# The max sweep of a graph network on 128 partitions, in pairs of blocks, with every fourth pair's rows looked up on TensorE

### What does this kernel compute?

```python
h = jnp.maximum(_layernorm(x, axis=-1), 0.0)
xi, xj = h[dst], h[src]
m = jnp.concatenate([xi, xj - xi], axis=-1)
e = jax.nn.relu(m @ W1.T + b1) @ W2.T + b2
agg = jax.ops.segment_max(e, dst, num_segments=3125)
x = x + jnp.where(jnp.isneginf(agg), 0.0, agg)
```

### Which lines change?

The last sweep gets a function of its own, `sweep_max`. It runs 101 steps, each on a pair of blocks and 128 partitions. Of every four pairs, three are gathered (eight indirect DMAs each) and the fourth is looked up on TensorE in five parts of 30 matmuls, which are put between the other work of four steps; VectorE makes the one-hot matrices in the same way. The destination's term is turned by plain matmuls against the identity, eight for a pair, since each half goes to its own partitions of one bank; the second weight stands twice on the diagonal of a 128x128 matrix. The node whose edges lie in both halves gets its start value and its maximum across the halves by a few operations of their own. In the middle of the sweep each scan has 128 partitions in place of 64.

```diff
@@ the set-up of weights and of the value that the second half starts from @@
+            for h in range(2):
+                last = pe.matmul(ps[4][h * D:(h + 1) * D, 4 * D:5 * D], w3b[:, :], ident[0:D, 0:D], start=True, stop=True)
...
+            for h in range(2):
+                half = slice(h * D, (h + 1) * D)
+                L.step(v, v.tensor_copy(w3d[half, half], ps[4][half, 4 * D:5 * D]))
...
+                for k in range(NK):
+                    last = pe.matmul(ps[0][D:2 * D, 0:1], rrows[:, k, 0:D], straddle[:, k:k + 1], start=k == 0, stop=k == NK - 1)
...
@@ the call @@
-        sweep("max", tab_d, A["src_it"])
+        sweep_max(tab_d, A["src_pair"], rn, 4, spare_pieces)
...
@@ the last block: the node whose edges lie in both halves @@
+                seam_rows(v)
+                L.step(v, v.tensor_scalar(straddle[:, :], straddle[:, :], 1.0, BIG, ALU.subtract, ALU.mult))
+                L.step(v, v.tensor_tensor(seam_part, seam_part, bcast(straddle[:, :], D), ALU.add))
                 for j in ALL:
                     sl = slots(j)
                     ends_gathered(v, j, False)
+                    L.step(v, v.tensor_tensor(gn[:, sl, :], gn[:, sl, :], seam_part[:, sl, :], ALU.max))
...
+                load_seam(sp)
                 store_groups(sp, out, xn)
@@ new: the sweep @@
+        cap2 = cap_d[0:NBP * BLK].rearrange("(h b e) -> b h e", h=2, e=BLK)
+        spread2 = spread_d[0:NBP * BLK, :].rearrange("(h b p c) f -> b p h (c f)", h=2, p=128, c=CPB)
+        EX2 = PC[:, 0:1824].rearrange("p (s h w) -> p s h w", s=3, h=2)
+        caps = PC[:, 1824:3360].bitcast(BF16).rearrange("p (s e) -> p s e", e=BLK)
+        held2 = PC[:, 3360:4384].rearrange("p (s e) -> p s e", e=BLK)
+        sums = PC[:, 4384:5920].rearrange("p (s e) -> p s e", e=BLK)
+        held_init = small[D:2 * D, 7, 8:9]
+        def sweep_max(table, idx_dram, look, every, pieces):
+            per, full = BODY, 16 * 2 * CPB
+            is_look = lambda u: u % every == every - 1
+            fetched = [u for u in range(per) if not is_look(u)]
+            slot = lambda u: fetched.index(u % per)
+            n_look = per // every
+            made = {2: (0, 1), 3: (2,), 0: (3,), 1: (4,)}
+            used = {2: (0,), 3: (1,), 0: (2,), 1: (3, 4)}
+            def group(s, i, l, c, per_look):
+                return i * (n_look * per_look) + (sent[s.num] + l * per_look + c + 1)
+            def parts_at(plan, i, u, left, do):
+                away = {2: 5, 3: 4, 0: 3, 1: 2}[u % every]
+                if left >= away:
+                    j = u + away
+                    for c in plan[u % every]:
+                        do(i + j // per, j % per, c)
+            with nc.Block() as block:
+                @block.sync
+                def _(sp):
+                    def body(i, u, left):
...
+                        gated(sp, scanned, through(scanned, i, u + 1 - FLAGS))
+                        for tile, rows_ in ((hold, hold2), (caps, cap2)):
+                            sp.dma_start(tile[:, u % FLAGS, :], rows_[i * per + u].unsqueeze(1).to_broadcast([2, D, BLK])
+                                         ).then_inc(flag_in[u % FLAGS], 16)
+                        gated(sp, heldt, through(heldt, i, u - 2))
+                        sp.dma_start(EX2[:, u % 3], spread2[i * per + u]).then_inc(spread_in[u % 3], 16)
+                    all_blocks(sp, body, count=HALF)
...
+                @block.gpsimd
+                def _(g):
+                    def body(i, u, left):
+                        if u % 2 == 0:
+                            s = idx_in[u // 2 % 3]
+                            gated(g, s, landed(s, i, u, 6))
+                        if is_look(u):
+                            return
+                        gated(g, turned_, through(turned_, i, u + 1 - per))
+                        for c in range(CPB):
+                            for h in range(2):
+                                q = (u % 2 * 2 + h) * CPB + c
+                                g.indirect_dma_start(GP[:, slot(u), c, h, :], None, table,
+                                                     bass.IndirectOffsetOnAxis(ap=idx[:, u // 2 % 3, q:q + 1], axis=0)
+                                                     ).then_inc(gathered[slot(u)], 16)
+                    all_blocks(g, body, count=HALF)
+                @block.tensor
+                def _(pe):
+                    def turn_spread(i, u):
+                        s = spread_in[u % 3]
+                        wait_for(pe, s, landed(s, i, u, 3))
+                        gated(pe, held_up, through(held_up, i, u))
+                        for c in range(CPB):
+                            for h in range(2):
+                                last = pe.matmul(ps[3][h * D:(h + 1) * D, c:BLK:CPB], EX2[:, u % 3, h, c * RW:c * RW + D],
+                                                 ident[:, :], start=True, stop=True)
+                        last.then_inc(heldt, 1)
+                    def look_up(i, u, c):
+                        if c == 0:
+                            gated(pe, joined, through(joined, i, u + 1 - every))
+                        gated(pe, onehot_up, group(onehot_up, i, u // every, c, CHUNKS))
+                        for k in range(CHUNK):
+                            for t in range(3):
+                                for h in range(2):
+                                    last = pe.matmul(ps[5][h * D:(h + 1) * D, :], pieces[:, c * CHUNK + k, t, :],
+                                                     onehot[:, c % OHR, k, h * BLK:(h + 1) * BLK],
+                                                     start=c + k + t == 0, stop=c + k + t == CHUNKS + CHUNK)
+                        last.then_inc(turned_ if c == CHUNKS - 1 else looked, 1)
+                    def turn(i, u):
+                        gated(pe, joined, through(joined, i, u - 1))
+                        s = gathered[slot(u)]
+                        gated(pe, s, landed(s, i, u, per, full))
+                        for c in range(CPB):
+                            last = pe.transpose(ps[u % 2][:, c:BLK:CPB], GP[:, slot(u), c].rearrange("p h f -> p (h f)"), ident[:, :])
+                        last.then_inc(turned_, 1)
+                    def turn_back(i, u):
+                        wait_for(pe, scanned, through(scanned, i, u + 1))
+                        gated(pe, copied, through(copied, i, u - 1))
+                        for c in range(CPB):
+                            last = pe.transpose(ps[6 + u % 2][:, c * 128:(c + 1) * 128], run[:, u % 2, c:BLK:CPB], ident[:, :])
+                        last.then_inc(backt, 1)
+                    def body(i, u, left):
+                        wait_for(pe, relued, through(relued, i, u + 1))
+                        gated(pe, scanned, through(scanned, i, u))
+                        pe.matmul(ps[4][:, :], w3d[:, :], sums[:, u % 3, :], start=True, stop=True).then_inc(mixed, 1)
+                        if left > 1:
+                            turn_spread(i, u + 2)
+                            if not is_look(u + 2):
+                                turn(i, u + 2)
+                        if not first(i, u):
+                            turn_back(i, u - 1)
+                        parts_at(used, i, u, left, look_up)
+                        if not left:
+                            turn_back(i, u)
+                    for u in range(2):
+                        turn_spread(0, u)
+                        turn(0, u)
+                    pe.wait_ge(split_act, sent[split_act.num] + 3)
+                    for c in range(2):
+                        look_up(0, every - 1, c)
+                    all_blocks(pe, body, count=HALF)
+                @block.vector
+                def _(v):
+                    L = dve_line
+                    L.step(v, v.memset(run[:, :, :], -BIG))
+                    L.step(v, v.memset(held2, 0.0))
+                    L.step(v, v.tensor_copy(held2[D:2 * D, 1, BLK - 1:BLK], held_init))
...
+                    def match(i, u, c):
+                        l = u // every
+                        if c == 0:
+                            wait_for(v, src_in[l], landed(src_in[l], i, l, n_look, 16, n_look))
+                            wait_for(v, onehot_up, group(onehot_up, i, l - 1, CHUNKS - 1, CHUNKS))
+                            v.tensor_copy(src_ps, src_rows[l].bitcast(F32)).then_inc(src_up, 1)
+                            wait_for(v, src_up, group(src_up, i, l, 0, 1))
+                        if c == 1:
+                            wait_for(v, turned_, through(turned_, i, u + 1 - every))
+                        elif c != 2:
+                            lo, co = (l - 1, OHR) if c == 0 else (l, c - OHR)
+                            wait_for(v, looked, group(looked, i, lo, co, CHUNKS - 1))
+                        for k in range(CHUNK):
+                            n = c * CHUNK + k
```

(150 more changed lines are left out.)

9 lines of the change are left out of this document (2 added, 7 removed).

### What did one profiled run look like?

One profiled execution on the slowest core, in us unless ns is written; L12 is line 12 of the kernel. 1 busy time (PEld: TensorE's weight loads), 2 busy tenths in 40 slices (PEclk: granted clock), 3 DMA queues, 4 the chain that ended last, 5 costly groups with the idle time before them and its releaser, 6 DMA issues. The chain is left out here.

```text
span 6674.8 us, 93840 instructions
## 1 busy us (share of the span) xinstructions
PE 4703.3 (70%) x25732; PEld 2386.7 (36%) x25732; DVE 4144.2 (62%) x5449; ACT 1050.9 (16%) x2570; POOL 4156.6 (62%) x4319
## 2 busy tenths in 40 slices
PE   4686585777775767765767674667777364999996
PEld 2343242444443334333333342222222252333332
DVE  6888875677755666654666662444444686666665
ACT  0000001000012222222222221111111121222221
POOL 5566544777747756536756533777777136777776
PEclk9888786888867888886888885555555585555555
DMA  5454241444425444424544433545454393444443
GB/s 113 112 153 116 80 107 44 86 87 92 84 66 108 104 96 102 94 61 102 107 98 98 96 73 100 127 115 131 127 130 128 81 303 90 111 111 111 110 111 86
DMA packets 813392, 709.50 MB, mean 106 GB/s; under 512 B 327091, under 2 KB 708038, under 8 KB 809036
## 3 DMA queue, kind: packets, MB, share of 16 engines
q1 hardware_dynamic: 370760, 307.07, 17.7%
q0 software_dynamic: 163392, 179.39, 15.7%
q10 hardware_dynamic: 279092, 221.24, 10.2%
HBM read 458.15 MB, written 248.73 MB: 106 GB/s over the span
## 5 line engine op out<-in xcount | busy, mean ns | idle before, releaser
L1010 POOL DMA_INDIRECT G<-tab_d,idx x2368 | 2295.9, 970 | 1342.0 <-issue 767.7
L1102 DVE TENSOR_SCALAR work<-ps,node_no 125x1024 bf16<-125x1024 int16 x2700 | 1816.6, 740 | 791.1 <-PE ps L1029 788.6
L716 POOL DMA_INDIRECT G<-tab_d,idx x1616 | 1544.0, 955 | 520.3 <-issue 488.6
L1029 PE MATMUL ps<-work,PB 125*64 125x512 bf16 x11250 | 1328.0, 400 | 0.0
L1029 PEld LDWEIGHTS ps<-work,PB 125*64 125x64 bf16 x11250 | 649.9, 116 | 666.9 <-issue 142.8
L1163 ACT ACTIVATE O<-ps 128x512 f32<-128x512 f32 x404 | 241.3, 597 | 3020.8 <-PE ps L1065 2958.9
L813 DVE TENSOR_TENSOR work<-ps,work 76x512 f32<-76x512 f32 (+1 forms) x404 | 276.6, 685 | 624.0 <-PE ps L740 583.6
L1133 DVE TENSOR_TENSOR_SCAN run<-hold,run,ps 128x512 f32<-128x512 bf16 x404 | 513.6, 1271 | 234.0 <-PE ps L1039 198.7
L740 PE MATMUL ps<-ident,G 128*76 128x128 f32 (+1 forms) x1616 | 417.0, 413 | 330.8 <-DMA G<-tab_d,idx 256.2
L1065 PE MATMUL ps<-ident,run 128*128 128x128 f32 x1616 | 355.7, 357 | 406.6 <-DVE run L1133 397.5
L1029 PE MATMUL ps<-work,node_tiles 125*64 125x512 bf16 x4950 | 596.7, 407 | 0.0
(11 more groups left out here) (282 smaller groups left out, 3406.5 us busy)
## 6 DMA issues: line engine op xcount, KB each, us to landing
scan_d<-O ACTq DMA_DIRECT2D x505, 256.0 KB
G<-tab_d,idx POOLq DMA_INDIRECT x3984
work<-spread_d SPq DMA_DIRECT2D x404, 152.0 KB
hold<-hold_d SPq DMA_DIRECT2D x404, 128.0 KB
PC<-norm_d SPq DMA_DIRECT2D x68, 512.0 KB
spread_d<-PC ACTq DMA_DIRECT2D x28, 1152.0 KB
msg_d<-G ACTq DMA_DIRECT2D x202, 128.0 KB, 2.3
G<-msg_d SPq DMA_DIRECT2D x101, 256.0 KB, 7.6
```

What stands on the lines that cost most here:

```text
L716: g.indirect_dma_start(G[:, u, c, 0:width], None, table, bass.IndirectOffsetOnAxis(ap=idx[:, u // GRP, q:q + 1], axis=0)).then_inc(gathere ...
L1010: g.indirect_dma_start(GP[:, slot(u), c, h, :], None, table, bass.IndirectOffsetOnAxis(ap=idx[:, u // 2 % 3, q:q + 1], axis=0)).then_inc(g ...
L1029: last = pe.matmul(bank[h * D:(h + 1) * D, :], pieces[:, c * CHUNK + k, t, :], onehot[:, c % OHR, k, h * BLK:(h + 1) * BLK], start=c + k + ...
L1102: ins = v.tensor_scalar(onehot[:, c % OHR, k, :], src_ps.bitcast(I16), node_no[0:NP, n:n + 1], None, ALU.is_equal)
```

### How long did it take before?

| what | value |
|---|---|
| time, median of 3 runs | 6679.32 us (6674.94 to 6680.56) |
| profiled execution, own time | 6676.5 us |
| its span in the trace | 6674.8 us |
| TensorE matmul busy | 4703.3 us (70%) |
| VectorE busy | 4144.2 us (62%) |
| GpSimd busy | 4156.6 us (62%) |
| mean granted TensorE clock | 0.709 of full |
| TensorE's second-weight matmuls (L764), which only the last sweep has | in no window before 5620 us, in none after 6640 us |
| running maxima (L826), one for each block | 202 |

### What happened to the run time?

Run time went down by 1.4%.

The changed kernel takes 6585.44 us (median of 4 runs, 6580.54 to 6588.87) against 6679.94 us before (median of 4, 6674.94 to 6685.12): 0.9859 of the time, 95% interval 0.9847 to 0.9871, or 94.5 us less. The profiled execution took 6588.87 us, its span is 6587.2 us.

The account below looks back on a forecast made before the run. TensorE was to become the bound at 8.1 to 9.2 us a pair, taken as 8.9; 101 steps are 900 us, plus about 35 us, 935 against 1,025: 90 us saved, so 6588 us, range 6500 to 6710 us.

Parts of the forecast that it names:

- Four gathers hold a block to 4.98 us.: Last sweep before the change: GpSimd issues gathers at 1.25 us each and waits for nothing but issue; a pair costs 10.0 us.
- TensorE is just behind, 4.57 us a block.: Last sweep before the change: TensorE busy 642.27 of 700 us at a clock of 0.50, close behind GpSimd's gathers.
- Gathers 7.5 us a pair, VectorE 7.6 us.: Changed sweep: six gathers a pair on average, 7.5 us; VectorE with halved scans and add, one-hot matrices and a copy, 7.6 us.
- TensorE 8.1 to 9.2 us a pair at a clock of 0.85, and so the bound.: Changed sweep: lookups and turnings 5.7 us, second-weight matmul 1.15, plain turnings 1.2 to 2.3; little room over VectorE and GpSimd.
- 8.9 us a pair: Step time taken for the changed sweep from TensorE's 8.1 to 9.2 us with some waits; 101 steps are 900 us.
- its uneven parts cost some waits: Changed sweep: TensorE's uneven parts were expected to cost some waits, no separate size given, before 8.9 us was taken.
- a row that the prediction used for its prices: Earlier paired sweep: TensorE's lookups and turnings priced at 5.7 us a step, from 155.18 us in 200 at clock 0.85.
- 35 us for start, end and the seam between the halves: Changed last sweep: splitting the table, filling and draining the pipeline and the seam add about 35 us to 900 us.
- the stretch of 1,025 us: Last sweep before the change, from about 5615 to 6640 us; forecast to shrink to 935 us, 90 us saved.
- The way to the other side, a clock that lookups in short parts do not lift: Changed sweep: at 0.50 TensorE over 12 us a step, about 6,920 us; at 0.70 near 6,710; slower by over 0.2%: 0.17.
- Lookups in parts: Changed sweep: TensorE gets 37.5 lookup matmuls a step at 0.118 us, 4.4 us, in short parts between float32 work.

### Why was the prediction right?

The main cause of the gain is that GpSimd's issue of gathers, 1.25 us each, was the floor of the last sweep at 10.0 us a pair, and that a quarter of the gathers moved to TensorE. With all else changed and every pair gathered, the kernel took 6685.67 us, as before (ratio 1.0003, interval 0.9993 to 1.0013), and 481 gathers filled 600 us. What made the move pay is that TensorE and VectorE, relieved by working on 128 partitions, could take the lookups in parts beside their other work, and that TensorE got nearly its full clock: 0.93 in place of 0.50. That the width is needed for this is argued from the busy times (with every pair gathered TensorE is busy 265 us of 600 and VectorE 195, before they were busy 642 and 439 of 700); lookups in the sweep on 64 partitions were not run.

Point by point:

- *"Four gathers hold a block to 4.98 us."* Right. The kernel before with three gathers a block took 6562.73 us, 117 to 121 us less than before.
- *"TensorE is just behind, 4.57 us a block."* The order was right, the size was not: with the gathers relieved, TensorE, busy 600 of 600 us, needs 4.40 us a block. The 4.57 was busy time over blocks, taken where TensorE still stood idle at times. Added up by group, its matmul records take 4.8 us a block in both kernels; they lie over each other, and more so when no gap is between them.
- *Gathers 7.5 us a pair, VectorE 7.6 us.* Right within 0.4 us. VectorE's busy time is 492.17 us in a window of 600, 7.2 us for each pair of 8.82 us, and GpSimd waits for other engines at times.
- *TensorE 8.1 to 9.2 us a pair at a clock of 0.85, and so the bound.* This is the step that failed. TensorE's busy time is 518.08 of 600 us, 7.6 us a pair, 0.4 below even the low end of the sum, and TensorE is not the bound: it and VectorE wait for each other in turn.
- *8.9 us a pair.* Measured 8.82, but from other terms: 7.6 us of work and 1.2 us in which TensorE waits, once in four pairs, 4.8 us. The prediction names the waits ("its uneven parts cost some waits") but gives them no size; between its sum of 8.1 to 9.2 us and the 8.9 that it takes, they have 0.8 us at most and nothing at the upper end. In truth they are over an eighth of the time. Nor do the uneven parts make them alone, but also the place of the one-hot matrices in VectorE's order: with these put last, and the work the same, the kernel took 6521.24 us, 64 us less than the changed kernel. The sum had too much work and too little waiting, and the two cancelled each other. The sign was in a row that the prediction used for its prices: in the earlier sweep in pairs VectorE stood 54.7 of 200 us for lookup matmuls.
- *35 us for start, end and the seam between the halves, beside 101 steps.* Too low. By the traces the stretch of 1,025 us became 87.6 us shorter, some 937 us; 101 pairs of 8.82 us are 891 of them, and about 46 are left. The first second-weight matmul comes 29.5 us later than before, and 3.0 us are added at the end. These 11 us too few and the 9 us too many in the steps (900 for 891) cancelled as well.
- *The way to the other side, a clock that lookups in short parts do not lift.* It did not come about, and the reason behind it was wrong: the lookups are not needed to lift the clock. With no lookup in the sweep, and TensorE busy 265 us of 600, the clock was 0.69 on average; in the sweep before, on 64 partitions and with three gathers a block, widening one matmul lifted it from 0.50 to 0.97, and replacing two of the three groups of transposes by plain matmuls lifted it to 1.00. The changed sweep has both, 128x128 matmuls and plain turnings. Which of the two did more in it was not separated.
- *Lookups in parts.* The prediction took this as given. Between two kernels with the one-hot matrices last in VectorE's step it is worth 155 us: 6676.56 us with a lookup in one piece, 6521.24 in parts.

The prediction, 6588 us against 6585.44 us measured, has the cause right: a quarter of the gathers off GpSimd, which set the pace. Its closeness to 3 us is luck, since too much work stands against too little waiting, and too long a step against too short a start.

### What carries over to other kernels?

When one engine sets the floor, moving work off it pays until the next engine is reached: read that engine's pace as the distance from start to start when it is never idle, not as its busy time. Work that is handed to two engines in turns (one makes a buffer, the other uses it) wants to be spread evenly, and in each engine's order it belongs behind the short steps for which the other engine waits; here the first was worth 155 us and the second 64. A TensorE stage whose clock stays at half although it is busy is worth a trial with a wider matmul, or with plain matmuls against the identity in place of transposes.

### What did the runs show of the hardware?

**A busy TensorE at half clock.** Where float32 matmuls of 64 rows and 64 columns and transposes made up all of TensorE's work (the sweep before, with three gathers a block in place of four), its clock was granted at 0.50, that is 1.2 GHz of 2.4, through 600 us in which the engine was busy in all 600. With the same work and the second-weight matmul widened to 128 rows and columns, the added part all zeros, it was granted at 0.97; with two of the three groups of transposes done by plain float32 matmuls, at 1.00. How these lift the clock stays open. It was not bfloat16 that was missing: the sweep on 128 partitions with every pair gathered has float32 alone and ran at 1.00 in some stretches and at 0.50 in others, as two windows show (length, busy time of TensorE, its weight loads, VectorE, ScalarE and GpSimd, granted clock, DMA share, GB/s):

```profile
6006.00:6010.00 4.00, 3.47 (x24) 3.17 (x25) 1.36 (x2) 0.00 (x0) 2.90 (x4) 0.50 0.47 135
...
6013.00:6017.00 4.00, 3.02 (x26) 2.05 (x26) 2.82 (x4) 0.60 (x1) 3.09 (x4) 1.00 0.27 51
```

The Trainium skill, "TensorE: Matmul & The Clock Gate", section "What's actually happening", says that the default state is the throttled one and that "activity releases the throttle". The two levels agree with the traces here (0.50 and 1.00, the same matmul 2.05 and 1.12 us); that activity is enough for the full clock does not, by the 600 us at 0.50, and there the measurement decides. Its section "Part 4: PE-mode transpose" says that the full clock does not engage for transposes; the run with plain matmuls agrees, and the run with the wider matmul shows that it can come with the transposes left in: four of them took 0.60 us there, against 1.06 us at 0.50.

**After a long wait the clock is half again.** In the changed sweep TensorE stood still for 4.81 us, and the next second-weight matmul took 2.05 us and the turnings behind it 1.98 us, against 1.12 and 1.09 us before the wait; so the waits cost more than their length. With the one-hot matrices last in VectorE's step, where the waits for the maximum came down to 16.8 us in 600, the clock was 1.00 in place of 0.93.

**Two halves of the array at once.** Sixteen float32 records of 128 columns, in turn on output partitions 0 to 63 and 64 to 127, took 1.09 us at full clock, as much as eight records on one half in the sweep on 64 partitions with plain turnings:

```profile
6003.20 1.09 PE L730 MATMUL ps<-ident,work 128*64 128x128 f32 x8
```
